# Row-by-row gathers on SyncE for 16 edge chunks, and routing steps placed in proportion

## What was changed

In 16 of the 104 groups (every sixth from group 7) the last chunk is left out of GpSimd's gathers. SyncE loads the chunk's 128 node numbers into one partition, reads them into registers eight at a time, and starts one transfer per row from the table into a side buffer, spread over the steps of the six groups before; then it copies the side buffer into the chunk's place. The counts that ScalarE waits for follow. For routing, the least count of four steps per place goes, and steps are laid out in proportion between the places at which each round's sends are due, 12 places (three tiles) ahead of the first fetch of that round instead of 4.

```diff
+SIDE_EVERY, SIDE_LOAD = 6, 8
+SIDE = list(range(SIDE_EVERY + 1, GROUPS - 2, SIDE_EVERY))
+SIDE_ROWS = -(-P // (4 * SIDE_EVERY - 2))
...
-ROUTE_STEPS = 4
...
+def pooled_to(k):
+    return sum(16 * (min(CB, REAL - g * CB) - (g in SIDE)) for g in range(k % NR, k + 1, NR))
...
-        for j in range(min(CB, REAL - k * CB)):
+        for j in range(min(CB, REAL - k * CB) - (k in SIDE)):
...
+def side_rows(sp, S, B, i):
+    if i < len(SIDE):
+        at = SIDE[i] * CB + CB - 1
+        sp.dma_start(B.side_id[:, :], B.src[at:at + 1, :]).then_inc(S.side_id, 16)
+        yield
+        sp.wait_ge(S.side_out, side_out_to(i))
+        sp.wait_ge(S.side_id, side_ids_to(i + 1))
+        for p in range(0, P, SIDE_LOAD):
+            _, nodes = B.nc.values_load_multi_w_load_instructions(
+                B.side_id[0:1, p:p + SIDE_LOAD], engines=[mybir.EngineType.SP], min_val=0, max_val=N_PAD - 1,
+                skip_runtime_bounds_check_because="a node of the graph")
+            for j, node in enumerate(nodes, p):
+                sp.dma_start(B.side[j:j + 1, :], B.table[bass.ds(node, 1), :]).then_inc(S.side_in[i % NXB], 16)
+                if j % SIDE_ROWS == SIDE_ROWS - 1:
+                    yield
+
+def side_chunk(sp, S, B, k):
+    i = SIDE.index(k)
+    sp.wait_ge(S.side_in[i % NXB], side_in_to(i))
+    sp.wait_ge(S.sum, (k - NR + 1) * CB)
+    sp.dma_start(B.rows[k % NR][:, CB - 1, :], B.side[:, :]).then_inc(S.side_out, 16)
+
 def edges_sync(sp, S, B):
+    side = side_rows(sp, S, B, 0)
     beside = Beside(mix_sync(sp, S, B), mlp_sync(sp, S, B), merge_sync(sp, S, B))
     for k in range(GROUPS):
         if NR <= k + 2 < GROUPS:
             edge_ids(sp, S, B, k + 2)
+        if k + 1 in SIDE:
+            for _ in side:
+                pass
+            side_chunk(sp, S, B, k + 1)
+            side = side_rows(sp, S, B, SIDE.index(k + 1) + 1)
         for _ in range(3):
             beside()
+            next(side, None)
...
         beside()
+        next(side, None)
...
     def copy_scores(k):
         r, b = k % NR, k % 2
-        a.wait_ge(S.rows_in[r], 16 * (CB * (k // NR) + min(CB, REAL - k * CB)))
+        a.wait_ge(S.rows_in[r], pooled_to(k))
+        if k in SIDE:
+            a.wait_ge(S.side_out, side_out_to(SIDE.index(k) + 1))
...
-EARLY = 4
+EARLY = 12
...
 def paces():
-    sent = sent_at()
-    needs = [sent[r] for r in tile_order()]
-    needs[0] = max(needs[0], sum(round_steps(r) for r in range(FIRST_ROUNDS + 1)))
-    total, counts = 0, []
-    for t in range(len(needs)):
-        counts.append(max([ROUTE_STEPS] + [-(-(need - total) // max(i - EARLY, 1)) for i, need in enumerate(needs[t:], 1)]))
+    sent, order = sent_at(), list(tile_order())
+    due = [(0, sum(round_steps(r) for r in range(FIRST_ROUNDS + 1)))]
+    due += [(order.index(r) - EARLY * (1 + (r == len(ROUNDS) - 1)), sent[r]) for r in range(FIRST_ROUNDS, len(ROUNDS))]
+    counts, total = [], 0
+    for t in range(len(order)):
+        (t0, n0), (t1, n1) = next(((a, b) for a, b in zip(due, due[1:]) if t <= b[0]), due[-2:])
+        counts.append(max(n0 - (-(n1 - n0) * (t - t0) // (t1 - t0)) - total, 0))
         total += counts[-1]
     return counts
```

More of the change, by code:

```diff
@@ L141, in __init__ @@
         self.ix_hot, self.ix_hist, self.ix_sums = new("ix_hot_ready"), new("ix_histogram"), new("ix_sums")
-        self.a_w, self.a_x, self.a_xt, self.a_h = new("a_weights_in"), several("a_x_in", NXB), several("a_xt_in", NXB), several("a_h_out", NXB)
+        self.a_w, self.a_x, self.a_xt, self.a_h = new("a_weights_and_side_ids_in"), several("a_x_in", NXB), several(
+            "a_xt_in_and_side_out", NXB), several("a_h_out_and_side_rows_in", NXB)
+        self.side_id, self.side_out, self.side_in = self.a_w, self.a_xt[0], self.a_h
         self.wcat, self.a_zero = new("wcat_ready"), new("frag_zeroed")
@@ L269, in __init__ @@
     def __init__(self, nc, a, out):
-        self.a, self.out = a, out
+        self.nc, self.a, self.out = nc, a, out
         dram = lambda name, shape: nc.dram_tensor(name, shape, F32, kind="Internal").ap()
@@ L334, in __init__ @@
         self.wgt = A("g_w", [P, P], F32)
+        self.side, self.side_id = A("side_rows", [P, ROW], F32), A("side_ids", [1, P], I32)
         mark_mlp = nc.sbuf_base
@@ L1221, in edges_pool, with side_ids_to, side_out_to, side_in_to @@
                                  in_offset=bass.IndirectOffsetOnAxis(ap=B.srcix[:, col:col + 1], axis=0)).then_inc(S.rows_in[b], 16)
+def side_ids_to(i):
+    return 64 + 16 * i
+def side_out_to(i):
+    return 16 * len(range(0, len(LOADED), NXB)) + 16 * i
+def side_in_to(i):
+    return 16 * len(range(i % NXB, NS, NXB)) + 16 * P * (i // NXB + 1)
 def edge_ids(sp, S, B, k):
```

## The program it belongs to

```python
xn = _layernorm(x)
x = x + gnn(xn, edge_index, W, a_src, a_dst) + mix(xn, ...)
x = x + ffn(_layernorm(x), gate_w, gate_b, W1, b1, W2, b2)

# gnn: h = xn @ W per head; s_src, s_dst = h . a_src, h . a_dst
ea = leaky_relu(s_src[:, src] + s_dst[:, dst]).T
ea = softmax of ea over the edges of each dst
out = segment_sum(h[src] * ea, dst)
# ffn: probs = softmax(x @ gate_w + gate_b); the two best experts of each row
out = sum over e of cw[:, e] * (gelu(x @ W1[e] + b1[e]) @ W2[e] + b2[e])
```

## Baseline

| | |
|---|---|
| time, median of 3 runs | 3803.04 us (3795.8 to 3811.55) |
| profiled execution | 3806.13 us, span 3804.9 us |
| PE busy | 2873.1 us (76%) |
| VectorE busy | 2017.1 us (53%) |
| ScalarE busy | 1543.1 us (41%) |
| GpSimd busy | 2242.7 us (59%) |
| gathers, L1220 | x1661, 1598.2 us, mean 962 ns |
| granted TensorE clock, mean | 0.868 |

### Profiler output for the unedited kernel

One profiled execution on the slowest core, in us unless ns is written; L12 is line 12 of the kernel. 1 busy time (PEld: TensorE's weight loads), 2 busy tenths in 40 slices (PEclk: granted clock), 3 DMA queues, 4 the chain that ended last, 5 costly groups with the idle time before them and its releaser, 6 DMA issues.

```text
span 3804.9 us, 42149 instructions
## 1 busy us (share of the span) xinstructions
PE 2873.1 (76%) x11566; PEld 2154.7 (57%) x11566; DVE 2017.1 (53%) x5421; ACT 1543.1 (41%) x3381; POOL 2242.7 (59%) x2200
## 2 busy tenths in 40 slices
PE   8457776788877878787787877566328887899999
PEld 6335544556555555555555555444227675777887
DVE  7344445556566566565665665566544453453222
ACT  5224433444444444434444444333214444444443
POOL 0456666666666666666666666665356566656444
PEclk9768877888889898999998898777659898999999
DMA  9866655455555555555555554554636565556553
GB/s 279 254 190 168 166 139 153 131 140 148 147 145 155 138 147 151 139 147 152 148 148 139 143 151 131 140 142 132 217 126 151 125 142 143 137 112 130 117 87 57
DMA packets 399207, 561.97 MB, mean 148 GB/s; under 512 B 72713, under 2 KB 319519, under 8 KB 398794
## 3 DMA queue, kind: packets, MB, share of 16 engines
q0 software_dynamic: 124704, 298.62, 30.7%
q1 hardware_dynamic: 197033, 171.49, 15.3%
q10 hardware_dynamic: 77161, 88.52, 9.2%
HBM read 403.25 MB, written 170.61 MB: 151 GB/s over the span
## 4 chain that ended last, share of the span: by engine, by line
PE 57%; another core or an unknown queue 15%; issue 10%; ACT 10%; DVE 5%; ACTq 1%; DMA 1%; POOL 1%; DVEq 0%; SPq 0%; POOLq 0%
PE bank L1284 19%; PE bank L2185 8%; PE bank L2198 7%; PE bank L1072 6%; PE bank L1083 5%; ACT fout L1338 4%; PE bank L1045 2%; PE bank L853 1%; PE bank L593 1%; PE bank L594 1%; PE bank L2174 1%; ACT L1324 1%; DVE rows L1430 1%; PE bank L1805 1%
## 5 line engine op out<-in xcount | busy, mean ns | idle before, releaser
L1220 POOL DMA_INDIRECT rows<-table,srcix x1661 | 1598.2, 962 | 894.1 <-issue 357.7
L1284 PE MATMUL bank<-rows,onehot 128*128 128x272 f32 x3328 | 1017.8, 446 | 412.1 <-ACT fout L1338 284.8
L1338 ACT ACTIVATE fout<-bank 128x272 f32<-128x272 f32 x1664 | 623.8, 398 | 1123.8 <-PE bank L1284 552.0
L1284 PEld LDWEIGHTS bank<-rows,onehot 128*128 128x128 f32 x3328 | 668.7, 214 | 676.9 <-ACT fout L1338 348.3
L1430 DVE TENSOR_TENSOR rows<-rows,bank 128x1024 f32<-128x1024 f32 x416 | 484.5, 1215 | 343.4 <-ACT rows L1329 227.0
L2274 POOL DMA_INDIRECT out<-x_y,x_dest x210 | 331.8, 1580 | 336.9 <-DVE x_y L2255 189.1
L2185 PE MATMUL bank<-x_int,x_w1c 128*128 128x256 f32 x1680 | 399.0, 392 | 30.6 <-ACT x_w1c L2214 17.0
L2198 PE MATMUL bank<-e_w,x_ht 128*128 x1680 | 394.0, 388 | 7.5 <-issue 7.0
L2185 PEld LDWEIGHTS bank<-x_int,x_w1c 128*128 128x128 f32 x1680 | 329.6, 198 | 85.0 <-issue 38.0
L2198 PEld LDWEIGHTS bank<-e_w,x_ht 128*128 128x128 f32 x1680 | 318.9, 195 | 53.8 <-issue 12.5
L2223 ACT ACTIVATE x_ht<-bank,x_b1c 128x256 f32<-128x256 f32 x420 | 175.3, 472 | 423.5 <-PE bank L2185 322.2
(11 more groups left out here) (376 smaller groups left out, 3166.2 us busy)
## 6 DMA issues: line engine op xcount, KB each, us to landing
frag<-fout ACTq DMA_DIRECT2D x104, 544.0 KB
x_in<-sorted_d SPq DMA_DIRECT2D x105, 260.0 KB
rows<-table,srcix POOLq DMA_INDIRECT x1661
x_b2c<-in_L_ffn_b SPq DMA_DIRECT2D x105, 128.0 KB
frag<-in_x ACTq DMA_DIRECT2D x1, 13416.0 KB
table<-hr SPq DMA_DIRECT2D x24, 544.0 KB, 3.8
xs<-in_x SPq DMA_DIRECT2D x24, 512.0 KB
xg<-in_x SPq DMA_DIRECT2D x24, 512.0 KB
```

The costliest lines, as they stand in the source:

```text
L1220: p.indirect_dma_start(out=B.rows[b][:, j, :], out_offset=None, in_=B.table[:, :], in_offset=bass.IndirectOffsetOnAxis(ap=B.srcix[:, col:c ...
L1284: pe.matmul(B.banks[2 + c % 3][:, 0:ROW], B.onehot[k % 2][:, j, :], B.rows[k % NR][:, j, :], start=True, stop=True).then_inc(S.sum, 1)
L1338: a.activation(B.fout[k % 2][:, j, :], B.banks[2 + c % 3][:, 0:ROW], ACT.Copy).then_inc(S.ev, 1)
```

## Timing with the edit

Slower: a run takes 3.6% more time than it did.

The changed kernel takes 3949.74 us (median of 10 runs, 3930.59 to 3971.24) against 3814.17 us of the kernel before on the same chips (10 runs): ratio 1.0365, 95% interval 1.0335 to 1.0395. It is slower by 3.65%.

What follows compares the result with a forecast made beforehand. The prediction held no engine full in the edge stage, and TensorE busy 85 of 100 us in the expert stage while routing runs. 3803 - 3 (gathers) - 18 (routing) = 3782, plus 4 for sends, copies and contention: 3786 us, range 3745 to 3835.

Steps and rivals of the forecast that it cites:

- It fits beside the other loads: Edge stage, SyncE's queue: 128 single-row transfers, about 58 us, with 16 register loads make 90 us, within about 143 us.
- Slower if a row costs SyncE 1.2 us: Edge stage: 154 us a chunk against 143, so 176 us more, about 3,960 us; slower by over 0.5% had chance 0.24.
- GpSimd is not the limit: Edge stage: others don't wait for GpSimd; 16 gathers removed free 23 us, mostly becoming waits for sums; 3 us credited.
- Routing gives 18 us: Expert stage: routing at about 3.2 steps per place instead of 4 gives its chain more time, saving 18 us.
- fifth of 90 us: Expert stage: roughly 600 us of stretches while routing runs lose 15%, 90 us; a fifth, 18 us, expected back.

## Looking back

### Why the prediction was wrong

Forecast were 3786 us, 0.4% faster; measured were 3949.74 us, a ratio of 1.0365 to the kernel before (1.0335 to 1.0395).

**The main cause: SyncE was filled up.** SyncE now starts 128 row transfers with addresses from registers for each of 16 chunks, one by one, and has to read the registers first. That cost it 120 us a chunk (its own time, all but its waits, rose from 391 of 2400 to 2315 of 2540 us in the edge stage), and only 118 of the 142 us of six groups had been free. With nothing to spare it fell behind: ScalarE stood idle for 149 us in front of side chunks that were not there, and the edge stage grew by 164 us. With one transfer in place of the 128 rows, all else kept, the kernel ran at 0.9945 of the time before; with half as many chunks, at 0.9991.

**"It fits beside the other loads": the step that failed.** The prediction priced a chunk at about 90 us of SyncE (58 us for rows at 0.4 to 0.5 us, 32 us for register loads at 2 us), set that against the 143 us of six groups, and gave SyncE's other loads no time. Both sides were off. A chunk took 120 us: from one row's start to the next it was 0.87 us on average, not 0.4 to 0.5, which makes 111 us for 128 rows, while a register load took less than was allowed for (0.73 us, median). And the other work took 391 of 2400 us, 23 of the 142 us of six groups. Together that is 143 us, the whole room. What the prediction had looked at was the duration of single transfers, not the distance of their starts in a run of them, nor what else SyncE does.

**"Slower if a row costs SyncE 1.2 us": right in kind, near in time by luck.** This rival gave about 3,960 us, and 3949.74 us were measured. It saw rightly that what counts is the time from start to start, and that it can fill six groups. But a row took 0.87 us, 0.94 with its share of the register loads (120/128), and not 1.2 us, and the rival, too, left out the 23 us of other work. The two errors nearly cancel. Nor is the loss all late rows, as it had it; the next paragraph shows the rest.

**Not only the hand-off.** The hand-off is SyncE's copy of a side chunk into the row buffer, for which ScalarE waits. With the rows loaded but not used, and GpSimd gathering everything, the kernel still ran at 1.0171: VectorE waited for target ids (47 us), the MLP and the merge for their loads, where no wait for a load was listed before. That is about half of the way from 0.9966, measured with routing's new placing alone, to 1.0365. The other half came only where ScalarE waited for side chunks, too. How the two halves act on each other was not taken apart further.

**Not the transfers.** With the same 2,048 transfers from rows fixed in the program the kernel ran at 1.0007, with 53 us of SyncE for a chunk. The Trainium skill, in "DMA: Bandwidth & Descriptors", section "Rules for kernel authors", says that spreading transfers over the issuing engines brings no bandwidth and only saves sequencer issue time. No bandwidth came of it here: from 1500 to 1600 us the DMA engines moved 146 GB/s, against 152 before. The issue time that GpSimd saved was put on a queue that had no room for it.

**GpSimd is not the limit: right.** The prediction credited 3 us for the 16 gathers, since GpSimd spent 255 us of 2,000 waiting for sums. With the 128 rows of a chunk loaded by one transfer, GpSimd's relief kept, the kernel was 0.2% under the one with routing's new placing alone, with overlapping intervals. GpSimd's waits for sums from 500 to 2500 us were 280 us against 267 us with routing alone, more in the direction forecast, but two kernels with all gathers differ by as much (255 and 267). The 391 us of the changed kernel prove nothing on this, as its sums come late.

**Routing gives 18 us: right in size.** The prediction's fifth of 90 us was a guess. The stage after the edges went from 1119 to 1102 us, and with routing alone to 1105 us (ratio 0.9966), with TensorE's busy time unchanged at 880 us and its idle time down.

### What to carry to other kernels

Before work moves to an engine that looks idle, work out how much of its time is free in the stretch where the work will go, and price a piece by the distance from one start to the next in a run of such pieces, not by the duration of one. A load as large as the room already costs time, as the engine's older loads come late with the new. A queue that only starts transfers counts as busy in no table of the profile; its timeline and its waits show its load. The list of waits can be far from complete (1354 of 2009 us here), so look at the idle time in front of each waiting instruction. Where many small starts are needed, fixed addresses or one larger transfer take the load off the queue; spreading them over a longer time works too, as long as the rate stays well under the room.

### What was not expected of the hardware

A transfer of one row whose address is in a register took SyncE 0.87 us on average from one start to the next (0.69 us in a stretch of 8 in 5.50 us); with a fixed address it took 0.42 us (0.28 to 0.30 us in stretches of 12 in 3.41 us and 6 in 1.77 us). The arithmetic on the register, two instructions with medians of 37 and 29 ns, and the start, 225 ns, with short gaps make 0.41 us, and rows did start 0.41 us apart in quiet stretches (five rows from 1702.85 to 1704.71 us). The rest is pauses: about one in four of the moves and transfers of these rows was held up by some 0.7 us, in front of it or within it, and a row by register has three instructions where a fixed one has one. What the pauses are, the trace doesn't show.

A register load of SyncE for eight node numbers from SBUF took 728 ns (median of 256). The Trainium skill, in "Runtime: NRT & Kernel Launch", section "Instruction fetch mechanics", states about 200 ns for each register in loads that, by the same page, read HBM; as an estimate that would make 1.6 us for eight. For these loads from SBUF the measured 0.73 us decides.
